# Both ends of a three-stage attention kernel, and the seam between its global and its local attention

## The edit

- q and k of the global attention are made by one float32 matmul each from the unsplit input. The high and low parts, ScalarE's copy and VectorE's subtraction for them are gone, in all batches. VectorE norms batch 1 behind the first row maximum and the two outputs of v, no longer ahead of them.
- At the seam ScalarE evacuates the second tile's transpose ahead of the last apply, VectorE does the second tile's low part and the first tile's rotation of q ahead of the first tile's sum of squares and of the last sums. The last sums are cut in two, and what was in slots -1 and 0 is now in -1, 0 and 1. TensorE turns the identity matrix 28 times in slot -1. GpSimd adds q's parts of tile 0 earlier.
- At the end the last two groups' outputs go to four banks in halves, the residual and the statistics go by halves, and the last group is no longer applied by ScalarE: VectorE subtracts the mean while GpSimd makes the inverse deviation, and one instruction per tile multiplies and adds. The last group is stored in two halves.

```diff
@@ scalar, piece_out
                 if j < 2:
-                    A(xT_hi[:, c], bank(ps), ACT.Copy).then_inc(S["ch_hi"], 1)
                     done = A(xT[:, c], bank(ps), ACT.Copy)
@@ scalar, slot
-                    if here(t + 2) and l + t + 2:
+                    if here(t + 2) and l + t + 2 and (l or t >= 0):
                         h_evac(t + 2)
@@
                     slot(t)
                     if l == 0 and t == -2:
+                        h_evac(1)
                         o_apply(TILES - 1, TPB - 1, TILES + 1)
@@ vector, first batch
             dve.wait_ge(S["w_in_ld"], 3 * DMA)
-            V.tensor_copy(w_in_hi, w_in[:, 0:2 * DIM]).then_inc(S["w_in_ok"], 1)
-            dve.wait_ge(S["w_in_ok"], 1)
-            V.tensor_tensor(w_in_lo, w_in[:, 0:2 * DIM], w_in_hi.bitcast(f32), ALU.subtract).then_inc(S["w_in_ok"], 1)
             V.tensor_scalar(b_col[:, 0:1], b_col[:, 0:1], ATT_SCALE, None, ALU.mult).then_inc(S["a_bcol"], 1)
-            for h in range(2):
-                x_low(0, h)
             sequence_stats(1)
...
-            sequence_norm(1)
...
-                    if not last and i in (1, 2):
-                        x_low(bt + 1, i - 1)
...
             for j in range(2):
                 v_out(0, 0, j, 6 + j)
+            sequence_norm(1)
@@ vector, slot
-                    if here(t) and not (l and t == 0):
+                    if here(t) and t:
                         rotate(t, 0)
-                    if here(t + 1) and l + t + 1 and not (l and t == 0):
+                    if here(t + 1) and l + t + 1 and t:
                         h_low(t + 1)
...
                         rotate(t + 1, 1)
+                        if l == 0 and t == -1:
+                            h_low(1)
+                            rotate(0, 0)
+                        if l == 0 and t == 0:
+                            q_normed(0)
                         sumsq(t + 1)
...
                     if l == 0 and t == -1:
+                        early_sums()
+                    if l == 0 and t == 0:
                         last_sums()
-                    if l == 0 and t == 0:
+                    if l == 0 and t == 1:
                         last_norms()
@@ vector, end (new)
+                def end_center(g):
+                    dve.wait_ge(S["f_mv"], g + 1)
+                    rows = group_rows(g)
+                    for i in range(GT):
+                        last = V.tensor_scalar(rows[:, i, :], rows[:, i, :], mv[:, i, 0:1], None, ALU.subtract)
+                    last.then_inc(S["end_ctr"], 1)
+                def end_sum(g):
+                    dve.wait_ge(S["f_rs"], g + 1)
+                    dve.wait_ge(S["end_ctr"], 1)
+                    rows = group_rows(g)
+                    for i in range(GT):
+                        last = V.scalar_tensor_tensor(out=rows[:, i, :], in0=rows[:, i, :], scalar=rstd2[:, 1, i:i + 1],
+                                                      in1=xs[:, g * GT + i, :], op0=ALU.mult, op1=ALU.add)
+                        if i & 1:
+                            last.then_inc(S["f_end"], 1)
@@ tensor, piece
-                    pe.wait_ge(S["ch_lo"], 2 * q + h + 1)
-                    s, c = (j - 2) // 2, slice(h * BANK, (h + 1) * BANK)
-                    n = slice(s * DIM, (s + 1) * DIM)
-                    done = three_passes(bank(ps), w_in_hi[:, n], w_in_lo[:, n], xT_hi[:, c], xT_lo[:, c])
+                    s = (j - 2) // 2
+                    done = mm(bank(ps), w_in[:, s * DIM:(s + 1) * DIM], xT[:, h * BANK:(h + 1) * BANK],
+                              start=True, stop=True)
@@ tensor, slot
                         wscores(t)
+                    if l == 0 and t == -1:
+                        keep_busy(28)
                     if here(t + 1):
                         turn_k(t + 1)
```

More of the change, by code:

```diff
@@ L174, in build_program @@
         turned = (5, 2)
-        names = """consts iota0 h_go w_in_ld w_in_ok ch_hi ch_lo x_first band_ok tab_part w_part wa_ld wf_ld x_ld zeroed n_step n_mv n_rstd ln_step ln_mv ln_rs x1_step a_xn ch_ps
+        names = """consts iota0 h_go w_in_ld x_first band_ok tab_part w_part wa_ld wf_ld x_ld zeroed n_step n_mv n_rstd ln_step ln_mv ln_rs x1_step a_xn ch_ps
             ch_a ch_v a_sc a_nm a_exp a_pt a_pt_a a_pt_v a_pv a_o a_oap a_bcol dve_step pool_step stream h_ld0
@@ L180, in build_program @@
             vs_lo1 o_ps ot_ok wo_ps q_turned k_turned hc_ld0 hc_ld1 c_step c_mv c_part c_rs c_hn c_t_ps c_hT c_hi c_lo
-            c_g_ps c_gel c_hid c_out_ps c_out_free f_step f_mv f_part f_rs f_app f_add f_end stored a_y a_rinv updated ones""".split()
+            c_g_ps c_gel c_hid c_out_ps c_out_free f_step f_mv f_part f_rs f_app f_add f_end f_half c_out_half end_res end_st end_ctr stored a_y a_rinv updated ones""".split()
         S = {n: sem(n) for n in names}
@@ L207, in down_bank, with end_bank @@
             return (2, 5)[g & 1] if l + 1 < DEPTH and g >= GROUPS - 2 else g & 1
+        def end_bank(g, h):
+            return ((0, 2), (1, 5))[g & 1][h]
         def hidden(gu, m):
@@ L221, in yslot @@
             return bounded(t + (t >> 3) + 1, 1, BATCH * (TPB + 1) - 1)
-        xT_hi, xT_lo = w_qkv_hi[:, 0:SEQ], w_qkv_lo[:, 0:SEQ]
-        w_in_hi, w_in_lo = w_1_hi[:, 0:2 * DIM], w_1_lo[:, 0:2 * DIM]
         block = ctx.enter_context(nc.Block())
@@ L343, in store @@
                 def store(g):
[L344 to L347, removed]
+                    sp.wait_ge(S["f_add"], g + 1)
+                    if g == GROUPS - 2:
+                        sp.wait_ge(S["f_end"], 1)
                     sp.dma_start(out_t[g >> 1][:, (g & 1) * GT:(g & 1) * GT + GT, :], group_rows(g)).then_inc(S["stored"], DMA)
@@ L354, in _ @@
                         load_attention_weights(l + 1)
-            for g in range(GROUPS - 8, GROUPS):
+            for g in range(GROUPS - 8, GROUPS - 1):
                 store(g)
-            sp.wait_ge(S["stored"], DMA * GROUPS)
+            for h in range(2):
+                sp.wait_ge(S["f_end"], 2 + h)
+                sp.dma_start(out_t[BATCH - 1][:, GT + 2 * h:GT + 2 * h + 2, :],
+                             group_rows(GROUPS - 1)[:, 2 * h:2 * h + 2, :]).then_inc(S["stored"], DMA)
+            sp.wait_ge(S["stored"], DMA * (GROUPS + 1))
         @block.gpsimd
@@ L472, in _ @@
                 for t in range(TILES + 1):
-                    if t >= 1:
+                    if t >= 1 and l + t > 1:
                         q_added(t - 1)
@@ L476, in _ @@
                         k_added(t)
+                        if l == 0 and t == 0:
+                            q_added(0)
                         inverse_norms(t)
                         k_normed(t)
-                    if l == 0 and t == 0:
+                    if l == 0 and t == 1:
                         slot_norms(SLOTS - 1, 1, SLOTS - 3)
@@ L514, in _, with last_rstd @@
                         final_rstd(g - 4)
-            for g in range(GROUPS - 4, GROUPS):
-                final_rstd(g)
-                final_add(g - 2)
+            def last_rstd():
+                r = rstd2[:, 1]
+                pool.wait_ge(S["f_mv"], GROUPS)
+                pool.wait_ge(S["f_app"], GROUPS - 2)
+                pool.tensor_tensor(r, mv[:, 0:GT, 1], eps[:, 0:GT], ALU.add).then_inc(S["f_part"], 1)
+                pool.wait_ge(S["f_part"], 3 * (GROUPS - 1) + 1)
+                pool.tensor_tensor(r, r, half_neg[:, 0:GT], ALU.pow).then_inc(S["f_rs"], 1)
+            final_rstd(GROUPS - 4)
+            final_add(GROUPS - 6)
+            final_add(GROUPS - 5)
+            final_rstd(GROUPS - 3)
+            final_add(GROUPS - 4)
+            final_rstd(GROUPS - 2)
+            final_add(GROUPS - 3)
+            last_rstd()
+            pool.wait_ge(S["f_app"], GROUPS - 1)
+            rows = group_rows(GROUPS - 2)[:, 2:GT, :]
+            pool.tensor_tensor(rows, rows, xs[:, (GROUPS - 2) * GT + 2:(GROUPS - 1) * GT, :], ALU.add).then_inc(S["f_add"], 1)
         @block.scalar
@@ L690, in final_apply @@
                         last.then_inc(S["f_app"], 1)
+                    elif g == GROUPS - 2:
+                        last.then_inc(S["f_half"], 1)
                 def group_norm(g):
@@ L736, in _ @@
                         gelus(g, (2,))
-            for g in range(GROUPS - 3, GROUPS):
-                final_apply(g)
+            final_apply(GROUPS - 3)
+            final_apply(GROUPS - 2, (0, 1))
+            final_apply(GROUPS - 2, (2, 3))
         @block.vector
@@ L763, in _ @@
             yt_ = lambda bt, i: ys[:, bass.ds(bt * (TPB + 1) + 1 + i, 1), :].rearrange("p a c -> p (a c)")
[L765 to L770, removed]
             def v_out(q, u, j, ps):
@@ L940, in _, with early_sums @@
             dve.sem_inc(S["tab_ok"], 1)
-            def last_sums():
+            def early_sums():
                 for k in (3, 2):
@@ L950, in last_sums @@
                 dve.sem_inc(S["stream"], 1)
+            def last_sums():
                 x1_sum(B1, TPB - 1, T - 1)
```

(61 more changed lines are left out.)

## What the kernel has to compute

```python
# x is (8, 1024, 128), all float32
def attn(x, W, b):                       # global causal attention, one head of 128
    q, k, v = jnp.split(jnp.einsum('btc,cd->btd', x, W) + b, 3, axis=-1)
    w = jnp.einsum('btc,bTc->btT', q, k) / math.sqrt(128)
    return jnp.einsum('btT,bTc->btc', softmax(causal(w)), v)

def layer(x, wqkv, qs, ksc, wo, lg, lb, w1, b1, w2, b2):   # local attention, 8 heads of 64
    q, k, v = jnp.split(shift_token(x) @ wqkv, 3, axis=-1)
    q, k = rotary_xpos(l2norm(q) * qs, l2norm(k) * ksc)
    x = x + local_attention(q, k, v) @ wo        # windows of 64 that look one window back
    a, g = jnp.split((layernorm(shift_token(x)) * lg + lb) @ w1 + b1, 2, axis=-1)
    return x + (a * gelu(g)) @ w2 + b2

x = x + layernorm(attn(layernorm(x), W, b))
y = layernorm(x)
for l in range(2):
    y = layer(y, ...)
out = x + layernorm(y)
```

## The kernel as it stood

| what | value |
|---|---|
| median of three runs | 1527.13 us |
| the profiled execution, its own time | 1531.51 us |
| its span | 1529.7 us |
| TensorE busy, share of the span | 95% |
| VectorE | 88% |
| ScalarE | 80% |
| GpSimd | 67% |
| TensorE's granted clock over the span | 0.983 of full |
| TensorE busy from 150 to 250 us | 92.40 us |
| TensorE busy from 250 to 340 us, granted clock there | 77.01 us, 0.91 |
| TensorE busy from 340 to 380 us | 39.57 us |
| TensorE busy in the last 10 us | 0.00 us |

### Profiler output for the unedited kernel

The page is one execution under the profiler, slowest core; times in us unless marked ns, Lnnn a source line. Parts: engine busy times, 40 slices in busy tenths (PEclk is TensorE's granted clock), DMA queues, the critical chain, the costliest instruction groups (busy, mean ns, idle before and its releaser), DMA issues.

```text
span 1529.7 us, 44643 instructions
## 1 busy us (share of the span) xinstructions
PE 1450.6 (95%) x15958; PEld 1195.3 (78%) x15958; DVE 1341.0 (88%) x3313; ACT 1228.4 (80%) x3873; POOL 1026.9 (67%) x1015
## 2 busy tenths in 40 slices
PE   7999996999999999999899989999999999998997
PEld 5777764788888888888778867888888888876886
DVE  6787776999999999999768779999999999995776
ACT  5676664889999999999744458999999999986886
POOL 3544345888888888888422178888888888881555
PEclk9999998999999999999999999999999999998999
DMA  5100000122222122221121112222222222211132
GB/s 156 35 1 1 1 5 6 41 45 45 45 45 45 45 46 59 45 45 44 36 66 35 27 27 58 45 45 45 45 45 45 54 50 45 45 40 28 45 74 69
DMA packets 125834, 66.10 MB, mean 43 GB/s; under 512 B 89476, under 2 KB 108848, under 8 KB 125616
## 3 DMA queue, kind: packets, MB, share of 16 engines
q1 hardware_dynamic: 125616, 63.24, 17.9%
HBM read 8.92 MB, written 4.19 MB: 9 GB/s over the span
## 4 chain that ended last, share of the span: by engine, by line
DVE 41%; PE 37%; issue 12%; ACT 8%; POOL 1%; ACTq 0%; POOLq 0%; DVEq 0%
DVE wnegmax L1012 11%; DVE sums L986 10%; DVE region L996 10%; PE PS L1227 7%; PE PS L1229 5%; PE PS L1496 5%; PE PS L1228 5%; ACT region L604 5%; PE PS L1295 5%; PE PS L1265 4%; DVE region L1007 3%; PE PS L1280 2%; DVE hT_lo L978 2%; DVE ys L1030 2%; PE PS L1470 1%
## 5 line engine op out<-in xcount | busy, mean ns | idle before, releaser
L461 POOL TENSOR_TENSOR rr<-ss,half_neg 128x16 f32<-128x16 f32 x128 | 372.6, 2911 | 144.4 <-DVE region L1007 143.4
L621 ACT ACTIVATE region<-PS,wnegmax 128x128 f32<-128x128 f32 x1024 | 366.0, 391 | 0.9 <-DVE wnegmax L1012 0.8
L439 POOL TENSOR_TENSOR region<-region 128x512 f32<-128x512 f32 x256 | 323.0, 1282 | 21.4 <-DVE region L1130 15.9
L996 DVE TENSOR_TENSOR region<-PS,tab 128x1024 f32<-128x1024 f32 x254 | 310.0, 1221 | 23.1 <-ACT region L604 9.2
L621 ACT ACTIVATION_READ_ACCUMULATOR region<-PS,wnegmax 128x1 f32 x1024 | 236.4, 231 | 0.0
L1227 PE MATMUL PS<-w_qkv_hi,hT_hi 128*128 128x512 f32 x384 | 177.3, 462 | 24.7 <-DVE hT_lo L978 14.3
L604 ACT ACTIVATE region<-PS 128x512 f32<-128x512 f32 x254 | 152.9, 602 | 46.7 <-PE PS L1229 46.3
L1023 DVE TENSOR_TENSOR region<-region,PS 128x512 f32<-128x512 f32 x256 | 175.9, 687 | 8.8
L1012 DVE TENSOR_REDUCE wnegmax<-PS 128x4 f32<-128x512 f32 x256 | 174.5, 682 | 5.2 <-PE PS L1414 5.2
L1374 PE MATMUL PS<-ident,region 128*128 128x128 f32 x1024 | 155.0, 274 | 6.8 <-DVE region L1023 5.0
L636 ACT ACTIVATE region<-PS 128x512 f32<-128x512 f32 x256 | 156.3, 611 | 5.3 <-PE PS L1374 5.3
(11 more groups left out here) (152 smaller groups left out, 3309.6 us busy)
## 6 DMA issues: line engine op xcount, KB each, us to landing
region<-region SPq DMA_DIRECT2D x254, 128.0 KB, 2.3
region<-ys SPq DMA_DIRECT2D x128, 32.0 KB, 1.7
region<-ys SPq DMA_DIRECT2D x32, 128.0 KB
out<-ys SPq DMA_DIRECT2D x16, 256.0 KB, 2.4
xs<-in_L_attn_x SPq DMA_DIRECT2D x7, 512.0 KB, 3.9
region<-ys SPq DMA_DIRECT2D x128, 28.0 KB, 1.8
region<-ys SPq DMA_DIRECT2D x32, 112.0 KB
region<-ys SPq DMA_DIRECT2D x128, 3.8 KB, 2.0
```

Source lines behind the costliest of these rows:

```text
L439: return pool.tensor_tensor(halves(rsum[:, s * INNER:(s + 1) * INNER]), halves(terms[:, s, 0, :]), halves(terms[:, s, 1, :])[:, :, ::-1, : ...
L461: pool.tensor_tensor(rr[:], ss[:, t % 2, :], half_neg[:], ALU.pow).then_inc(S["rr_ok"], 1)
L621: last = A(wprob[:, r, g, :], bank(3 + r, P, g * P), ACT.Exp, bias=wnegmax[:, h:h + 1], accum_out=wrowsum[:, u, 4 * r + g:4 * r + g + 1])
L996: V.tensor_tensor(terms[:, s].rearrange("p a (h d) -> p a h d", d=DH), bank(s).rearrange("p (h d) -> p h d", d=DH).unsqueeze(1).broadcast_ ...
```

## Measured

About level: a run takes 0.45% less time than it did.

| what | before | after |
|---|---|---|
| median | 1527.51 us (7 runs, 1525.68 to 1531.04) | 1521.32 us (7 runs, 1519.58 to 1522.39) |
| ratio to before | | 0.9955, 95% interval 0.9945 to 0.9964 |
| span of the profiled execution | 1529.7 us | 1520.2 us |
| VectorE, ScalarE, GpSimd busy | 1341.0, 1228.4, 1026.9 us | 1334.3, 1219.4, 1023.5 us |

The kernel is 6.2 us faster. The spans differ by 9.5 us, more than the medians; a second profile of the kernel before has a span of 1527.6 us, so part of that is variation between executions.

What follows compares the result with a forecast made beforehand. The prediction took TensorE to bound global attention, VectorE the local tiles, and a serial tail to follow the last matmul. Its terms, 0 - 1.7 - 3.5 - 2.7 = -7.9 us, gave 1519.2 us, range 1514.5 to 1525.

Steps and rivals of the forecast that it cites:

- Global attention: Seven batches of q and k: longer float32 pieces add 4.2 us, the dropped copy and a hidden piece leave about 0.
- Start: Before the first row maximum: VectorE's low part and the norm of batch 1 leave the path, 1.7 us off.
- Seam: From global attention to local tiles: second tile's matmuls start near 252 us, not 257.88; VectorE binds from tile 2; 3.5 us off.
- End: After the last matmul: fused instructions replace apply and add, last residual, statistics and store are halved; 2.7 us off.

## Looking back

### Why the prediction was right in total and wrong in two terms

The forecast was 1519.2 us, 7.9 us less, with a range of 1514.5 to 1525; measured are 1521.32 us, 6.2 us less. The total held by luck: two terms missed by over 3 us each, one to either side, and nearly cancelled. The main causes of the outcome are two: ScalarE's second copy of the input (it wrote the high part for the products in three passes), which is gone from the start and from the head of every later batch of global attention, and the shorter tail. With q and k by float32 matmuls as the only change the kernel took 1523.75 us beside 1527.18, and with the dropped copy put back into that kernel 1526.81 us. The tail brings 2.2 us in the medians and 2.9 us in the traces.

- **Global attention, forecast 0: the step that failed.** The forecast charged 0.15 us for three of four float32 pieces in each batch, since the chain of waits before showed the pieces under TensorE, and took 0.5 us back for the copy. The copy's term was right: from the row maximum at the head of a batch to the values it took 2.96 us and takes 2.47 us. The charge was wrong. With the copy put back and TensorE's pieces still 0.15 us longer, a batch took 28.51 us, as before the change (28.52), and without the copy 28.05 us. The piece lies in TensorE's order between the turns of the probabilities and the values, and the values wait for ScalarE's evacuation of the turned probabilities: 1.30 us from the first turn to the first weight load of the values in both kernels, and the piece of 0.86 us just fits in. The seven periods bring 3.1 us together, where 0 was forecast; 2.5 us of it comes back with the copies, and the rest, most of it from the second period, has no known cause.
- **Start, forecast 1.7 us: the size was near, the mechanism right only in part.** With the change of q and k alone, the values of tile 1 of batch 0 started at 22.40 us, against 24.73 and 24.68 us in two profiles of the kernel before: 2.3 us. The forecast had VectorE's low part and the norm of batch 1 leave the path. But 1.3 of the 2.3 us are ScalarE's copies, which it counted in the batches and not here: with them put back the values start at 23.70 us. And the norm only moved: it is on the chain with 2.13 us afterwards as well. In the other 1.0 us lies, besides VectorE's work, that before TensorE went idle ahead of these matmuls and ran below its full clock from 20 to 24 us (0.69 and 0.50 granted). In the changed kernel's own profile it is only 0.6 us: its first float32 matmuls of q and k take 4.67 us for eight records in the timeline where five other executions of the same instructions needed 3.67.
- **Seam, forecast 3.5 us: the second step that failed.** The early start of the second tile came as forecast (its sum of squares 3.3 us earlier, counted from the end of attention), and the first came 1.3 us later, also as forecast. Wrong was that from the third tile on VectorE's own work would bind and keep the lead. The first tile's norms come from GpSimd (two sums of 1.29 us and 2.92 us of inverse norms, all on the chain). VectorE's second sum of squares stands behind them, and so does the turn of the first tile's k, for which TensorE waited 1.9 us. Behind the last sums on VectorE the third tile's matmuls then start only at 259.65 us. TensorE, idle for much of this time, fell to half its clock there and again near 270 us, on the chain both times. By the fifth tile the lead is 0.1 us, and with the seam as before the kernel takes 1521.58 us beside the changed kernel's 1521.32. With the clock held by further turns of the identity matrix, 44 in place of 28 and 10 and 18 more ahead of the third and the fourth tile's matmuls, the fifth sum of squares comes 2.0 us earlier and the kernel takes 1517.26 us. So 2.0 of the 3.3 us of lead were lost to the clock; the other 1.3 us were lost with the clock up, and their cause stays open. That the 28 turns would fall into idle time was right, but they do not hold the clock long enough: without them the time is 1521.63 us. The forecast also read the lower clock too dear: it set a first pass of 0.79 us against 0.24 us, but a first pass behind a wait takes 0.50 us at the full clock, so the price is 0.3 us there and 0.2 us for each pass behind it. The Trainium skill, "TensorE: Matmul & The Clock Gate", What's actually happening, has the array at 1.2 GHz when idle and 2.4 GHz when busy. The traces agree: passes of 512 columns start 0.43 us apart behind a half-idle stretch and 0.23 us apart with the gaps filled.
- **End, forecast 2.7 us: right.** From the last gate (VectorE's last multiplication in the feed-forward groups) to the end it was 14.9 us and is 12.0 us, and it is 12.1 us with the seam left as before. ScalarE's apply of 1.65 us and VectorE's add of 0.69 us behind it became fused instructions of 1.60 us together. How much of the rest is the halves was not tried apart.
- **What stays open:** the terms as the traces have them, 2.3, 3.1, 0 and 2.9 us, make 8.3 us, and the medians 6.2 (5.5 to 8.4 by the interval). Executions of one kernel differ by 3 us (the changed one, 7 runs) to 8 us (the one before, 31 runs), and 1.8 us of the start are missing in the one profile of the changed kernel; how often that happens in its other executions was not measured.

### What to carry to other kernels

- A piece of work that the chain of waits books under an engine may only fill a wait. Before you charge a longer piece, look at what stands behind it in that engine's order: if that waits for another engine's copy of the same length, only the excess over the wait costs. Here 0.71 and 0.86 us both fitted under the wait.
- Where tiles are small at the head of a loop, look for a second operation on the same input on the engine that carries the chain there. Here dropping two copies of 512 columns per batch was worth 0.47 us a batch and 1.3 us at the start.
- When work at a seam is moved forward, follow the lead to the first period in steady state, and read the granted clock on the way: here TensorE waited in other places than before, and its clock fell in other places. Fill the new gaps and measure again: 0.1 us of the lead was left with one gap filled, 2.1 us with all three.

### What the runs showed of the hardware

- Turns of the identity put where TensorE is idle changed the seam by 0.4 us when they covered the first gap only, and by 2.0 us more when they covered all three. With two gaps left open the clock fell near 270 us, with the first 28 turns as without them; with all three filled the granted clock stayed at 1.00 from 244 to 280 us. Two gaps filled out of three was not tried.
- The granted clock reads 1.00 from 8 to 14 us in the changed kernel's profile, while in the timeline the first eight records of q and k take 4.67 us and the six turns of the identity ahead of them 1.49 us; in five other executions of the same instructions they take 3.67 and 0.82 us. The first 16 turns of all, from 4.2 us on, take 3.28 to 3.68 us in all eight profiles, over 0.2 us each where the six later ones take less than 0.14, and the column reads 1.00 there too. So a slow stretch of TensorE near the start need not show in that column; the lengths of known instructions show it.
